# VectorE scales z, adds b and makes the first sloped points right behind the normalisation; GpSimd adds to x and splits the queries later

**Trace summary.** The page is one execution under the profiler, slowest core; times in us unless marked ns, Lnnn a source line. Parts: engine busy times, 40 slices in busy tenths (PEclk is TensorE's granted clock), DMA queues, the critical chain, the costliest instruction groups (busy, mean ns, idle before and its releaser), DMA issues.

```text
span 582.5 us, 14912 instructions
## 1 busy us (share of the span) xinstructions
PE 528.5 (91%) x5480; PEld 391.4 (67%) x5481; DVE 411.7 (71%) x843; ACT 239.7 (41%) x447; POOL 205.1 (35%) x214
## 2 busy tenths in 40 slices
PE   2698889999899999999989998999899989999876
PEld 0387767667687677766766676757675767767555
DVE  3867885866877655486688768875888589755544
ACT  0246448413664217732264126421652167414421
POOL 9800123815170022371527243633454254301000
PEclk9999989999999999999999999999999999999869
DMA  7930003120312000302030303030303030000000
GB/s 250 328 132 3 1 1 106 30 109 17 107 31 106 0 0 14 105 30 106 14 105 28 108 14 105 28 108 6 113 28 108 0 119 16 0 1 15 1 0 15
DMA packets 18659, 35.08 MB, mean 60 GB/s; under 512 B 1660, under 2 KB 1760, under 8 KB 18636
## 3 DMA queue, kind: packets, MB, share of 16 engines
q1 hardware_dynamic: 18636, 34.78, 18.2%
HBM read 33.14 MB, written 1.64 MB: 60 GB/s over the span
## 4 chain that ended last, share of the span: by engine, by line
PE 62%; DVE 17%; issue 13%; POOL 5%; DVEq 2%; ACT 1%; POOLq 0%
PE psS L1066 10%; PE psK L1066 10%; PE psB L1047 8%; PE psK L1161 5%; PE psA L1035 4%; PE psK L1170 3%; POOL ctx_lo L427 3%; DVE tile_max L837 3%; PE psS L1302 2%; PE psS L1256 2%; DVE marked L921 2%; DVE near L915 2%; PE psK L1268 2%; PE psS L1191 1%; PE psA L1222 1%
## 5 line engine op out<-in xcount | busy, mean ns | idle before, releaser
L427 POOL TENSOR_TENSOR ctx_lo<-ctx,ctx_hi 128x512 f16<-128x512 f32 x90 | 110.5, 1262 | 0.0
L1066 PE MATMUL psK<-ctx_hi 128*128 128x256 f16 (+1 forms) x176 | 58.1, 330 | 14.7 <-POOL ctx_lo L427 14.6
L488 POOL TENSOR_TENSOR diag<-strip,ident_half 128x128 f32<-128x128 f32 x32 | 17.7, 559 | 148.8 <-ACT strip L547 148.8
L1066 PE MATMUL psK<-ctx_lo,ctx_hi 128*128 128x256 f16 (+1 forms) x176 | 57.9, 329 | 0.0
L1066 PE MATMUL psK<-ctx_hi,ctx_lo 128*128 128x256 f16 (+1 forms) x176 | 57.8, 329 | 0.0
L555 ACT ACTIVATE u_hi<-psA 128x400 f16<-128x400 f32 x28 | 14.1, 504 | 99.6 <-PE psA L1035 99.5
L775 DVE TENSOR_TENSOR u_lo<-psA,u_hi 128x400 f16<-128x400 f32 x28 | 16.1, 575 | 47.2 <-ACT u_hi L555 47.2
L648 ACT ACTIVATE probs<-psS,mask_cur 128x400 f32<-128x400 f32 x72 | 40.0, 595 | 12.9 <-PE psS L1260 12.9
L498 POOL TENSOR_TENSOR rstd<-moments,power 100x1 f32<-100x1 f32 x8 | 4.4, 554 | 112.7 <-DVE moments L943 112.7
L1066 PE MATMUL psS<-ctx_hi 128*128 128x128 f16 (+1 forms) x176 | 43.8, 273 | 0.0
L1066 PE MATMUL psS<-ctx_hi,ctx_lo 128*128 128x128 f16 (+1 forms) x176 | 43.8, 272 | 0.0
(11 more groups left out here) (279 smaller groups left out, 1397.5 us busy)
## 6 DMA issues: line engine op xcount, KB each, us to landing
ctx<-in_ctx SPq DMA_DIRECT2D x23, 768.0 KB, 4.8
ctx<-in_ctx SPq DMA_DIRECT2D x7, 512.0 KB
xq<-in_x SPq DMA_DIRECT2D x8, 200.0 KB
xr<-in_x SPq DMA_DIRECT2D x8, 200.0 KB
out<-pts SPq DMA_DIRECT2D x8, 200.0 KB
ctx<-in_ctx SPq DMA_DIRECT2D x21, 72.0 KB
k_stash<-in_L_xattn_Wq SPq DMA_DIRECT2D x1, 1024.0 KB, 9.7
k_stash<-in_L_xattn_Wk SPq DMA_DIRECT2D x1, 1024.0 KB, 11.9
```

Of the source, the lines that this page charges most:

```text
L427: pool.tensor_tensor(ctx_lo[0:rows, i + t, :], landing(c, o)[0:rows, t, :], ctx_hi[0:rows, i + t, :], ALU.subtract).then_inc(lo_ready, 1)
L488: pool.tensor_tensor(diag[:, i * P:i * P + P], strips[i][:, 0:P], ident_half[:], ALU.mult).then_inc(diag_ready, 1)
L1066: last = nc.tensor.matmul(strip_banks[k % 2][:, 0:D - k * P], left[:, c, k * P:k * P + P], right[:, c, k * P:D], start=i + j == 0, stop=False)
```

**Timings so far.**

| | before |
|---|---|
| median of 3 executions | 581.74 us (581.04 to 586.48) |
| profiled execution | 584.27 us |
| its span | 582.5 us |
| TensorE (PE) busy | 528.5 us, 91% |
| VectorE (DVE) busy | 411.7 us, 71% |
| ScalarE (ACT) busy | 239.7 us, 41% |
| GpSimd (POOL) busy | 205.1 us, 35% |
| chain that ended last | PE 62%, DVE 17%, issue 13%, POOL 5% |

**Reference program.**

```python
Q, K, V = x @ Wq.T + bq, ctx @ Wk.T + bk, ctx @ Wv.T + bv      # 32 heads
attn = softmax(where(mask != 0, Q K^T / sqrt(16), -inf))
y = x + (attn V) @ Wo.T + bo
points = (y - mean(y)) / sqrt(var(y) + 1e-5) * ln_g + ln_b      # z, then pts
idx = top_k(-distance(columns of ctx), 8)
for i in range(4):
    p = where(points >= 0, points, 0.01 * points)               # sloped points
    c = w_center[i] @ p                                         # fside[i]
    gn = w_neighbor[i] @ gather(p, idx)                         # fside[i] again
    points = (c + gn.sum(over the 8)) / 9 + points
```

**Change tried.** VectorE takes over two full-width operations from GpSimd (z times g, plus b) for all batches but the last, where it had them already, and makes the first sloped points `lre` right behind them instead of after the maxima of the next batch. GpSimd starts its second set of conversions when `lre` is there. Its addition of the bias to `xr` moves behind the first diagonal block, and its split of the queries behind the second.

```diff
--- before.py
+++ after.py
@@ -476,16 +476,16 @@
             def body(b, first, last):
                 n, before = tiles_of(pool, b)
 
-                pool.wait_ge(xr_landed, (b + 1) * 16)
-                pool.tensor_tensor(xr[:], xr[:], bo_rows[:], ALU.add).then_inc(xr_ready, 1)
-                if not last:
-                    split_queries(b + 1)
-
                 if not first:
                     pool.wait_ge(sq_done, b)
                 for i in range(KC):
                     pool.wait_ge(strip_ready, b * KC + i + 1)
                     pool.tensor_tensor(diag[:, i * P:i * P + P], strips[i][:, 0:P], ident_half[:], ALU.mult).then_inc(diag_ready, 1)
+                    if i == 0:
+                        pool.wait_ge(xr_landed, (b + 1) * 16)
+                        pool.tensor_tensor(xr[:], xr[:], bo_rows[:], ALU.add).then_inc(xr_ready, 1)
+                    if i == 1 and not last:
+                        split_queries(b + 1)
 
                 with pool.Fori(0, n) as s:
                     pool.wait_ge(v_ready, before + s + 1)
@@ -497,14 +497,7 @@
                 pool.wait_ge(ln_step, b * LN_STEPS + 3)
                 pool.tensor_tensor(rstd[:], moments[:, 1:2], power[:], ALU.pow).then_inc(rstd_ready, 1)
                 if not last:
-                    pool.wait_ge(ln_step, b * LN_STEPS + 4)
-                    pool.tensor_tensor(z[:], z[:], g_rows[:], ALU.mult).then_inc(scaled_ready, 1)
-                    pool.wait_ge(scaled_ready, b + 1)
-
-                    if not first:
-                        pool.wait_ge(stored, b * 16)
-                    pool.tensor_tensor(pts[:], z[:], b_rows[:], ALU.add).then_inc(pts_start, 1)
-                if not last:
+                    pool.wait_ge(lre_ready, b * BLOCKS + 1)
                     convert(b + 1, 1)
 
             batches(pool, body)
@@ -762,11 +755,6 @@
 
             v.wait_ge(table_ready, 1)
 
-            def graph_start(c):
-
-                v.wait_ge(pts_start, c + 1)
-                v.scalar_tensor_tensor(lre[:], pts[:], SLOPE, pts[:], ALU.mult, ALU.max).then_inc(lre_ready, 1)
-
             def graph_lo(c, k):
 
                 v.wait_ge(u_hi_ready, c * BLOCKS + k + 1)
@@ -848,7 +836,6 @@
                     v.wait_ge(row_max_clear, b + 1)
                     v.tensor_tensor(row_max[:], row_max[:], tile_max[:], ALU.max).then_inc(row_max_ready, 1)
                 if not first:
-                    graph_start(b - 1)
                     query_leads_diag(b)
                 for k in range(BLOCKS):
                     if not first:
@@ -944,14 +931,15 @@
 
                 v.wait_ge(rstd_ready, b + 1)
                 v.tensor_scalar(z[:], z[:], moments[:, 0:1], rstd[:], ALU.subtract, ALU.mult).then_inc(ln_step, 1)
-                if last:
-                    v.wait_ge(ln_step, b * LN_STEPS + 4)
-                    v.tensor_tensor(z[:], z[:], g_rows[:], ALU.mult).then_inc(ln_step, 1)
-                    v.wait_ge(ln_step, b * LN_STEPS + 5)
-
+                v.wait_ge(ln_step, b * LN_STEPS + 4)
+                v.tensor_tensor(z[:], z[:], g_rows[:], ALU.mult).then_inc(scaled_ready, 1)
+                v.wait_ge(scaled_ready, b + 1)
+                if not first:
                     v.wait_ge(stored, b * 16)
-                    v.tensor_tensor(pts[:], z[:], b_rows[:], ALU.add).then_inc(ln_step, 1)
-                    v.wait_ge(ln_step, b * LN_STEPS + 6)
+                v.tensor_tensor(pts[:], z[:], b_rows[:], ALU.add).then_inc(pts_start, 1)
+                v.wait_ge(pts_start, b + 1)
+                if not last:
+                    v.scalar_tensor_tensor(lre[:], pts[:], SLOPE, pts[:], ALU.mult, ALU.max).then_inc(lre_ready, 1)
                 return tiles
 
 
```

**After the run.** Run time went up by 1.2%.

The changed kernel takes 590.29 us (median of 6, 588.3 to 593.63) against 583.12 us for the kernel before on the same chips (median of 6, 581.04 to 586.48). The ratio is 1.0119 with a 95% interval of 1.0076 to 1.0163: slower by about 7 us, 1.2%.

What follows compares the result with a forecast made beforehand. TensorE, fed by VectorE's maxima, was taken to bound the seam between batches. +1 us (one-tile batches), +3 us (several tiles) and -0.8 us (batch 0) gave about +3 us: 584.5 us, range 580 to 587.

Steps and rivals of the forecast that it cites:

- What bounds the seam: Between two batches: TensorE, fed by VectorE's maxima, is the bound; its last score group waits for the fourth maximum.
- One-tile batches: Five batches with one tile of keys: maxima 1.55 us later, wait of 1.28 us for sloped points saved, +1 us.
- Several tiles: Two batches with several tiles: sloped points bound nothing, a late first maximum delays every following tile, 2 x 1.5 = +3 us.
- Batch 0: First batch: two of four diagonals come ahead of the query split that waits for ScalarE, -0.8 us.
- Additions and split into GpSimd's idle time: Between diagonals: later additions to x and the query split fall into GpSimd's 8.66 us of idle time, costing nothing.
- The strongest way to the other side: At seams: scores absorb the maxima's delay, 1.28 us saved in five batches, about 575 us; faster by over 1%: 0.12.

**Why the prediction was wrong.**

The prediction was 584.5 us, +3 us, with a range of 580 to 587; measured were 590.29 us, +7 us against the kernel before on the same chips. A seam is the passage from one batch to the next; five of the seven lead into a batch with one tile of keys, one into a batch with three and one into a batch with two.

**Main cause.** VectorE's three operations of 0.69 us now stand between the normalisation and the first maxima of the next batch. The first maxima come about 1.5 us late, TensorE waits for them in its score groups, and behind that wait its clock falls from 2.4 to 1.2 GHz for 3.4 us in the two batches that have further tiles of keys. Each of these two seams costs 3.03 us. At the first 1.49 us of it is the lateness and 1.53 us the slow clock (the operations of VectorE that close the first and the second tile lie 10.99 us apart instead of 9.46); at the second it is 1.71 and 1.32 us (10.75 instead of 9.43). Together that is 6.1 of the 6.7 us that the traces show between the first batch's normalisation and the last batch's distances. The prediction's terms were +1 us for the five seams into one tile, +3 us for the two others and -0.8 us in batch 0; measured were +0.65, +6.06 and nothing.

**What bounds the seam: right.** With the three operations ahead, the fifth to eighth score group each waited for VectorE (0.34, 0.17, 0.17 and 0.17 us in a one-tile batch), and with VectorE's part of the change alone the kernel took 590.81 us, with GpSimd's new order alone 582.22 us (583.78 us for the kernel before beside them).

**One-tile batches: right in the main.** The late maxima were forecast to be nearly paid back by the wait of 1.28 us for the sloped points, which would vanish: +1 us in five batches. It vanished, and the five batches cost +0.65 us (0.45 in the first, about 0.05 in each of the others). In the first of the five the step doesn't hold: the wait there was only 0.29 us in the kernel before. About 0.8 us came back there in another way, as two operations of VectorE that had been drawn out beside GpSimd's additions and split took 0.35 us each instead of 1.34 and 1.24; with GpSimd's new order alone that batch was 0.8 us shorter.

**Several tiles, the step that failed.** The prediction took 1.5 us for each late first maximum, 2 x 1.5 = +3 us. The lateness was right as a mechanism and nearly in size (1.49 and 1.71 us), but the sum had no term for what TensorE's idleness does to its clock: 1.53 and 1.32 us. With that idleness filled by products that nobody reads, the clock stayed at 2.4 GHz, the distance between the ends of the first two tiles' maxima was back at 9.46 us, and the kernel took 587.54 us, although the maxima came just as late. Against the kernel before with the same idle products, its two seams then cost 1.49 and 1.72 us: about what the prediction had for them. The Trainium skill (TensorE: Matmul & The Clock Gate, "A second HAM failure mode: psum-queue depth-cycling") describes a kernel in which TensorE "micro-idles between MM groups frequently enough that HAM oscillates" (HAM is the page's name for the clock gate). At these two seams the trace agrees, with waits of 0.28 (at the other 0.51) and three times 0.17 us between groups and the granted clock at 0.50 within 2 us of the last of them; at the seams into one-tile batches the clock stayed up behind waits of the same kind.

**Batch 0, a step that failed as well.** Two of the four diagonals, now made before the split of the queries that waits for ScalarE, were to bring 0.8 us. They brought nothing. TensorE's wait ahead of the sum of the diagonals ended on VectorE's row maximum (the operation that closes a tile's maxima) and not on GpSimd's diagonals, and it stayed as long as it was; in the waits of the changed kernel (in all, times, longest) it reads

```profile
PE psK L1204 <- DVE row_max L837: 3.8, 1, 3.8
```

and in those of the kernel before

```profile
PE psK L1216 <- DVE row_max L849: 3.8, 1, 3.8
```

The last of the four diagonals was ready at 73.6 us in the kernel before and VectorE's row maximum only at 74.2 us. The wait was in the profile, put down to VectorE; the term was taken from GpSimd's timeline without looking at what released TensorE.

**Additions and split into GpSimd's idle time: right.** With these two moved and nothing else changed, the kernel took 582.22 us against 583.78 (ratio 0.9978, 0.9956 to 1.0000), and the one batch that became shorter is the first with one tile.

**The strongest way to the other side.** That the scores absorb the late maxima did not come about. In the kernel before the last score group already started right behind the fourth maximum (254.04 and 253.98 us), so a late maximum makes it late: it started 7.77 us behind the residual's addition to z instead of 6.24.

**What stays open.** What decides whether a wait makes the clock fall. The same waits in one-tile batches of the changed kernel, where the dense distance products follow, brought no fall. With three other late operations of one input in the kernel before, one of the two seams with several tiles had a fall and the other, with the longer wait of 0.81 us, had none. The first 100 us and the last 50 us of the kernel also have falls that differ between executions, so what the measured 7 us holds besides the 6.7 us between them may be chance. The falls at the seams are read from one trace of each kernel: both seams in the two kernels with VectorE's part of the change, and neither in the kernel before and in the one with GpSimd's order alone. Whether a wait in the first tile alone could be filled without the 0.5 us in later tiles wasn't tried.

**What to carry to other kernels.**

Before work is moved from an idle engine to a feeding one, look at what stands behind it in that engine's order: here 2.2 us of VectorE work of its own took the place of GpSimd work that had been in the shadow, right ahead of the operations that feed TensorE. Where a change opens waits on TensorE between small groups of products, price them twice, for the wait and for a possible stretch at 1.2 GHz behind it, and look at the granted clock in windows of 1 us. An expected gain at a wait is real only if the releaser that the profile names for it is the one that the change makes earlier.

**What was not expected of the hardware.**

- Waits of 0.28 and three times 0.17 us, with 0.46 us more ahead of the next tile, were followed by 3.4 us at 1.2 GHz, which cost 1.53 us; with idle products in the waits the clock stayed at 2.4 GHz. The 0.46 us alone did nothing of the kind: 0.41 us stood there in the kernel before, and its clock stayed up.
- Three VectorE operations with two f32 inputs in SBUF took 8.47 us beside GpSimd work that reads SBUF, and single ones up to 6.08 us; three with one input took 2.15 us beside the same work. That choice of an idle operation made the kernel 61 us slower (644.63 against 583.78 us).
- A small VectorE operation suffers in the same way: the row maximum of 100x32 took 1.17 us while GpSimd converted, and 0.19 us alone.
